# Loading the first expert group inside the mix stage, splitting b1 in halves, running one early gelu, and building z in place

**Profiler page.** The page is one execution under the profiler, slowest core; times in us unless marked ns, Lnnn a source line. Parts: engine busy times, 40 slices in busy tenths (PEclk is TensorE's granted clock), DMA queues, the critical chain, the costliest instruction groups (busy, mean ns, idle before and its releaser), DMA issues. The chain is left out here.

```text
span 2216.2 us, 41391 instructions
## 1 busy us (share of the span) xinstructions
PE 2060.4 (93%) x14952; PEld 1723.7 (78%) x14952; DVE 1590.0 (72%) x3464; ACT 1139.2 (51%) x2299; POOL 977.4 (44%) x1451
## 2 busy tenths in 40 slices
PE   6999967999999999879995999999999999999996
PEld 5777754776667676658884989889989998998895
DVE  6676746999999999837883566666666666666665
ACT  4434332666666666646663444444444544444443
POOL 3555532999999999978770000000000000000001
PEclk9999985999999999979996999999999999999999
DMA  6555457545454445138876011111111112111101
GB/s 208 182 180 183 152 183 165 137 110 136 111 135 113 134 113 150 48 122 301 310 268 184 1 58 53 58 58 53 53 58 58 34 39 58 53 58 58 53 20 34
DMA packets 145404, 248.26 MB, mean 112 GB/s; under 512 B 18224, under 2 KB 70512, under 8 KB 145072
## 3 DMA queue, kind: packets, MB, share of 16 engines
q1 hardware_dynamic: 135984, 220.45, 33.8%
q10 hardware_dynamic: 9216, 25.17, 2.9%
HBM read 146.31 MB, written 96.63 MB: 110 GB/s over the span
## 5 line engine op out<-in xcount | busy, mean ns | idle before, releaser
L645 POOL TENSOR_TENSOR b_p_lo<-b_prob 128x512 f16<-128x512 f32 (+3 forms) x736 | 594.2, 845 | 52.0 <-ACT b_prob L670 52.0
L670 ACT ACTIVATE b_prob<-b_ps_second 128x512 f32<-128x512 f32 (+3 forms) x768 | 376.0, 490 | 181.6 <-PE b_ps_second L787 154.0
L1493 ACT ACTIVATE k_raw<-e_ps_h,e_b_sb 128x256 f32<-128x256 f32 x512 | 240.7, 470 | 423.8 <-PE e_ps_h L1622 423.7
L1610 PEld LDWEIGHTS e_ps_h<-k_w,f_w 128*128 128x128 f32 x3072 | 403.4, 189 | 36.0 <-issue 12.0
L1610 PE MATMUL e_ps_h<-k_w,f_w 128*128 128x256 f32 x3072 | 409.8, 283 | 12.2 <-DMA e_z_lo<-zm_tiles 11.6
L1643 PE MATMUL e_ps_y<-f_w,e_h_hi 128*128 128x512 f32 x1024 | 362.8, 395 | 0.0
L787 PE MATMUL b_ps_second<-b_qT,b_kT 128*128 128x512 f32 (+3 forms) x768 | 327.3, 427 | 8.3 <-DMA b_qT<-b_stage 8.0
L1543 DVE TENSOR_TENSOR k_raw<-k_raw,k_x_in 128x256 f32<-128x256 f32 x256 | 107.9, 421 | 307.7 <-ACT k_raw L1493 307.7
L94 POOL TENSOR_TENSOR e_coef<-e_mean_var,k_norm_consts 128x1 f32<-128x1 f32 x32 | 8.7, 272 | 719.0 <-DVE e_mean_var L1580 719.0
L1502 ACT ACTIVATE e_h_hi<-k_raw 128x256 fp32r<-128x256 f32 (+1 forms) x512 | 266.4, 520 | 84.9 <-DVE k_raw L1545 84.9
L801 PEld LDWEIGHTS b_ps_ctx<-b_v,b_prob 128*128 128x128 bf16 x2304 | 183.5, 98 | 155.4 <-POOL b_p_lo L645 62.5
(11 more groups left out here) (152 smaller groups left out, 3572.9 us busy)
## 6 DMA issues: line engine op xcount, KB each, us to landing
qk_cols<-a_qk_sb SPq DMA_DIRECT2D x128, 256.0 KB
b_qT<-qk_cols SPq DMA_DIRECT2D x192, 128.0 KB, 3.1
b_kT<-qk_cols SPq DMA_DIRECT2D x192, 128.0 KB, 3.5
xnT_tiles<-c_xnT ACTq DMA_DIRECT2D x32, 512.0 KB, 4.2
k_w<-xnT_tiles SPq DMA_DIRECT2D x16, 1024.0 KB, 5.2
v_rows<-a_v_sb SPq DMA_DIRECT2D x32, 388.0 KB, 5.8
b_v<-v_rows SPq DMA_DIRECT2D x16, 776.0 KB, 4.8
a_x_sb<-x SPq DMA_DIRECT2D x16, 512.0 KB, 5.7
```

What stands on the lines that cost most here:

```text
L645: nc.gpsimd.tensor_tensor(p_lo[:, r, :w], prob[:, r, :w], high_half(r)[:, :w], ALU.subtract).then_inc(lo_by_pool, 1)
L670: nc.scalar.activation(prob[:, n % RP, :w], ps_second[:, n % SB, :w], ACT.Exp, scale=SCALE).then_inc(exp_ready, 1)
L1493: nc.scalar.activation(h[:, f % 2, k], ps_h[:, bank(t, f), 0:G], ACT.Gelu_apprx_tanh, bias=b1_sb[:, f:f + 1]).then_inc((h0_ready, h1_ready ...
L1610: nc.tensor.matmul(ps_h[:, b, 0:G], wts.w1[:, w_, c, cols], xT[:, u, :, x_, c], start=first, stop=False, skip_group_check=True)
```

**Starting point.**

| what | value |
|---|---|
| time, median of 3 runs | 2217.09 us (2216.33 to 2217.59) |
| profiled execution | 2218.14 us, span 2216.2 us |
| PE, DVE, ACT, POOL busy over the span | 93%, 72%, 51%, 44% |
| 1160.0 to 1192.7 us (end of the mix) | PE busy 19.52 of 32.70 us, granted clock 0.60, DMA share 0.54 |
| 1192.7 to 1212.5 us (start of the experts) | PE busy 5.88 of 19.80 us, granted clock 0.67, DMA share 0.88 |
| 1212.5 to 1218.6 us | PE busy 6.10 of 6.10 us, granted clock 0.61 |
| 1218.6 to 1300.0 us | PE busy 81.40 of 81.40 us, granted clock 1.00, DMA share 0.10 |

**Reference program.**

```python
x = x + layernorm(attention(layernorm(x)))        # x: 4 x 1024 x 512, 16 heads, block mask
# mixture of low-rank experts, N = 4096 rows, D = 512, F = 2048, E = R = 8, top 2
xn = layernorm(x)
probs = softmax(xn @ W_r.T + b_r); w_topk, idx_topk = top_k(probs, 2)
base1 = xn @ W1.T + b1
u1 = einsum('nd,erd->ner', xn, A1)
for k in range(2):
    oh = one_hot(idx_topk[:, k], E)
    z1 = (u1 * oh[:, :, None]).reshape(N, E * R)
    h = gelu(base1 + z1 @ B1_rf * 2.0)            # tanh form
    u2 = einsum('nf,erf->ner', h, A2)
    z2 = (u2 * oh[:, :, None]).reshape(N, E * R)
    y = h @ W2.T + b2 + z2 @ B2_rf * 2.0
    res = res + w_topk[:, k:k+1] * y
x = x + layernorm(res)
```

**Modification.** Group 0's loads and `b1_sb` are issued by SyncE in step 35 of the mix (of -2 to 41), into buffers that the mix no longer reads. B1 is split in two halves, the first of which is enough for `low_rank` in slices 0 to 7. A gelu of one column runs on ScalarE before the wait for A2 and B2. In the mix z lies in the slot of its low part, and ScalarE takes the high part of z before it writes the masks.

```diff
 mix_phase, z:
-        z = s.sb("z", [P, 2, BT, ER])
         zs = s.sb("zs", [P, 2, BT, P], F32R)
+        z = zs[:, :, :, ER:2 * ER].bitcast(F32)
...
 mix_phase, SyncE, step t:
+                if t == NT + 3:
+                    sp.wait_ge(x1_ready, NT)
+                    sp.wait_ge(cT_in_psum, NT)
+                    sp.wait_ge(o_done, NT)
+                    for u in range(2):
+                        sp.wait_ge(xnT_stored[u], 16)
+                        sp.wait_ge(z_stored[u], 16)
+                    sp.wait_ge(wT_stored, 16)
+                    head.load(sp, 0)
...
 mix_phase, ScalarE:
+                    act.wait_ge(z_made, b + 1)
+                    nc.scalar.activation(zs[:, :, :, 0:ER], z, ACT.Copy).then_inc(z_hi, 1)
                     for k, name in enumerate(("twice1", "twice2")):
...
                     last.then_inc(masks_ready, 1)
-                    act.wait_ge(z_made, b + 1)
-                    nc.scalar.activation(zs[:, :, :, 0:ER], z[:], ACT.Copy).then_inc(z_hi, 1)
...
 mix_phase, VectorE, moved_parts:
-                    dve.wait_ge(z_hi, b)
+                    dve.wait_ge(z_in_psum, BT * b)
...
+class ExpertHead:
+    def load(self, sp, n):
+        ER, G, u = self.ER, self.G, n % 2
+        cols, tiles = slice(n * G, (n + 1) * G), slice(n * self.GT, (n + 1) * self.GT)
+        sp.dma_start(self.xT[:, u].rearrange("p t a c k -> p t (a c k)").bitcast(F32),
+                     self.xnT_tiles[tiles].rearrange("t p a c k -> p t (a c k)")).then_inc(self.x_loaded[u], 16)
+        z_hi, z_lo = self.z_hi[:, u], self.z_lo[u]
+        for dst, src in ((z_hi[0:ER], 0), (z_hi[ER:2 * ER], 0), (z_lo[0:ER], ER), (z_lo[ER:2 * ER], ER)):
+            sp.dma_start(dst.rearrange("r t k c -> r t (k c)").bitcast(F32),
+                         self.zm_tiles[tiles, src:src + ER, 0:2].rearrange("t r k c -> r t (k c)")).then_inc(self.z_loaded[u], 16)
+        if n == 0:
+            sp.dma_start(self.b1_sb[:], self.b1_cols).then_inc(self.b1_loaded, 16)
+        for k in range(2):
+            sp.dma_start(self.wk[:, u, k], self.w_rows[k, cols].partition_broadcast(P)).then_inc(self.wk_loaded[u], 16)
...
 expert_phase:
-        SMALL = ((raw, wts.b1[:], wts.b1[ER:2 * ER]),
+        b1_half = [slice(k * wts.F // 2, (k + 1) * wts.F // 2) for k in range(2)]
+        SMALL = ((raw[:, b1_half[0]], wts.b1[:, b1_half[0]], wts.b1[ER:2 * ER, b1_half[0]]),
+                 (raw[:, b1_half[1]], wts.b1[:, b1_half[1]], wts.b1[ER:2 * ER, b1_half[1]]),
...
-        B1, A2, B2 = 1, 3, 4
+        B1, A2, B2 = 2, 4, 5
...
 expert_phase, SyncE, step t:
                 if t.n == 0:
-                    load(t)
                     load_small()
...
+                    else:
+                        sp.wait_ge(small_lo, B2)
+                    head.load(sp, n.n)
...
 expert_phase, ScalarE:
-                if k == 1:
+                if k == 2:
+                    act.wait_ge(head.b1_loaded, 16)
+                    nc.scalar.activation(warm[:], b1_sb[:, 0:1], ACT.Gelu_apprx_tanh)
                     act.wait_ge(small_loaded, 64)
                 nc.scalar.activation(hi, src, ACT.Copy).then_inc(small_hi, 1)
             act.wait_ge(small_lo, B1)
-            act.wait_ge(consts_loaded, 32)
...
 expert_phase, VectorE:
-            dve.wait_ge(consts_loaded, 32)
+            dve.wait_ge(consts_loaded, 16)
...
 expert_phase, TensorE, low_rank:
-                if t.n == 0 and f == 0 and k == 0:
-                    pe.wait_ge(small_lo, B1)
+                if t.n == 0 and k == 0 and f in (0, FT // 2):
+                    pe.wait_ge(small_lo, 1 if f == 0 else B1)
```

More of the change, by code:

```diff
@@ L64, in __init__ @@
         self.id_made, self.norm_consts_made = s.sem("id_made"), s.sem("norm_consts_made")
+        self.waited = s.sem("waited")
 def make_norm_constants(nc, pool, norm_consts, made):
@@ L159, in project_phase @@
         v_stored = s.sems("v_stored", VB)
-        waited = s.sem("waited")
+        waited = consts.waited
         block = s.block()
@@ L853, in written_out, with mix_phase @@
         step(Tile(n, n % unroll, n // unroll, unroll, total))
-def mix_phase(nc, consts, early, ctx_rows, x, b_r, iota8, w1, w2, b1_lora, wts, x1_rows, xnT_tiles, zm_tiles, w_rows, w_sum):
+def mix_phase(nc, consts, early, head, ctx_rows, x, b_r, iota8, w1, w2, b1_lora, wts, x1_rows, xnT_tiles, zm_tiles, w_rows, w_sum):
     N, C = x.shape
@@ L1167, in moved_parts @@
                 if b >= 1:
-                    dve.wait_ge(z_hi, b)
+                    dve.wait_ge(z_in_psum, BT * b)
                 dve.wait_ge(hots_ready, b + 1)
                 for k, name in enumerate(("twice1", "delta")):
-                    last = nc.vector.tensor_tensor(z[:, k].rearrange("p t (e r) -> p (t e) r", r=R), u1[:].rearrange("p t (e r) -> p (t e) r", r=R),
-                                                   small[name][:].rearrange("p t e -> p (t e)").unsqueeze(2).broadcast_to([P, BT * E, R]), ALU.mult)
+                    last = nc.vector.tensor_tensor(z[:, k].rearrange("p t (e r) -> p t e r", r=R), u1[:].rearrange("p t (e r) -> p t e r", r=R),
+                                                   small[name][:].unsqueeze(3).broadcast_to([P, BT, E, R]), ALU.mult)
                 last.then_inc(z_made, 1)
@@ L1176, in moved_low @@
                 dve.wait_ge(z_hi, b + 1)
-                nc.vector.tensor_tensor(zs[:, :, :, ER:2 * ER], z[:], zs[:, :, :, 0:ER].bitcast(F32), ALU.subtract).then_inc(z_ready, 1)
+                nc.vector.tensor_tensor(zs[:, :, :, ER:2 * ER], z, zs[:, :, :, 0:ER].bitcast(F32), ALU.subtract).then_inc(z_ready, 1)
             def step(t):
@@ L1315, in piece, with __init__ @@
         return src, lambda wts, part: wts.w2[:, part, rows].rearrange("p t o -> p (t o)")
+class ExpertHead:
+    def __init__(self, s, early, xnT_tiles, zm_tiles, w_rows, b1_cols):
+        self.G, self.GT, self.ER = 256, 2, zm_tiles.shape[1] // 2
+        self.early, self.xnT_tiles, self.zm_tiles, self.w_rows, self.b1_cols = early, xnT_tiles, zm_tiles, w_rows, b1_cols
+        self.xT = early.w[:].rearrange("p b c o -> p (b c o)").rearrange("p (u t a c k) -> p u t a c k", u=2, t=self.GT, a=2, k=P)
+        self.z_hi = early.ctx_z[:].rearrange("p b o -> p (b o)").rearrange("p (u t k c) -> p u t k c", u=2, t=self.GT, k=2)
+        self.z_lo = [s.sb("z_lo0", [P, self.GT, 2, P], F32R)]
+        self.wk = early.x_in[:].rearrange("p u (k g) -> p u k g", k=2)
+        self.b1_sb = s.sb("b1_sb", list(b1_cols.shape))
+        self.x_loaded, self.z_loaded, self.wk_loaded = s.sems("cols_loaded", 2), s.sems("z_loaded", 2), s.sems("wk_loaded", 2)
+        self.b1_loaded = s.sem("b1_loaded")
+    def load(self, sp, n):
[11 more added lines that the diff above has]
+            sp.dma_start(self.wk[:, u, k], self.w_rows[k, cols].partition_broadcast(P)).then_inc(self.wk_loaded[u], 16)
 class ExpertWeights:
@@ L1330, in small, with expert_phase @@
         self.b2 = s.sb("b2", [P, 2, self.C], F32R)
-def expert_phase(nc, consts, early, wts, xnT_tiles, zm_tiles, w_rows, w_sum, x1_rows, b1_cols, b2_row, a2, b2_lora, out):
+def expert_phase(nc, consts, early, head, wts, zm_tiles, w_sum, x1_rows, b2_row, a2, b2_lora, out):
     N, C = out.shape
@@ L1351, in expert_phase @@
     with Space(nc, "e_") as s:
-        b1_sb = s.sb("b1_sb", [P, FT])
         b2_sb = s.sb("b2_sb", [P, C])
@@ L1355, in expert_phase @@
         raw = early.raw[:].rearrange("p b f -> p (b f)")
-        xT = early.w[:].rearrange("p b c o -> p (b c o)").rearrange("p (u t a c k) -> p u t a c k", u=2, t=GT, a=2, k=P)
-        z_hi = early.ctx_z[:].rearrange("p b o -> p (b o)").rearrange("p (u t k c) -> p u t k c", u=2, t=GT, k=2)
-        z_lo = s.sb("z_lo", [P, 2, GT, 2, P], F32R)
+        xT, z_hi, wk, b1_sb = head.xT, head.z_hi, head.wk, head.b1_sb
+        z_lo = head.z_lo = head.z_lo[:1] + [s.sb("z_lo1", [P, GT, 2, P], F32R)]
+        warm = s.sb("warm", [P, 1])
         masks = early.wr[:].rearrange("p b c r -> p (b c r)")[:, 0:2 * G].bitcast(F32).rearrange("p (t k c) -> p t k c", t=GT, k=2)
         h = raw[:, 0:6 * G].rearrange("p (b k g) -> p b k g", b=2, k=3)
-        wk = early.x_in[:].rearrange("p u (k g) -> p u k g", k=2)
         h_hi = s.sb("h_hi", [P, 2, 3, G], F32R)
@@ L1376, in expert_phase @@
         small_loaded, small_hi, small_lo = s.sem("small_loaded"), s.sem("small_hi"), s.sem("small_lo")
-        x_loaded, z_loaded, wk_loaded = s.sems("x_loaded", 2), s.sems("z_loaded", 2), s.sems("wk_loaded", 2)
+        x_loaded, z_loaded, wk_loaded = head.x_loaded, head.z_loaded, head.wk_loaded
         masks_loaded = s.sem("masks_loaded")
@@ L1413, in _ @@
         def _(sp):
[L1414 to L1424, removed]
             def load_small():
@@ L1430, in load_small @@
                     sp.dma_start(b2_raw[k * ER:(k + 1) * ER], b2_lora).then_inc(small_loaded, 16)
-                sp.dma_start(b1_sb[:], b1_cols).then_inc(consts_loaded, 16)
```

(15 more changed lines are left out.)

**Effect.** The edit saved 0.61% of the run time.

The change took 2204.01 us (median of 4 runs, 2201.51 to 2205.52) against 2217.34 us for the kernel before beside it (4 runs): a ratio of 0.9939 with a 95% interval of 0.9922 to 0.9956. The profiled execution of the change took 2201.51 us, its span is 2199.7 us; it was the shortest of its four runs, and the profiled execution before was 0.8 us above its median, so the two profiles show 3.3 us more gain than the medians.

What follows compares the result with a forecast made beforehand. Behind the meeting the kernel was taken as bound by loads, not TensorE. A restart 9.7 us earlier, less 0.5 us allowed for the mix, with nothing for z's order or the clock, gave 2208 us, range 2204 to 2211.5.

Steps and rivals of the forecast that it cites:

- TensorE is stopped by loads, first by group 0 and then by the first gelu: Start of the experts, kernel before: PE waits 11.62 us for group 0, then 5.89 us for the first gelu.
- The restart hangs on A2 and B2, and they stand behind group 0 in the queue: Start of the experts: TensorE's restart at 1211.12 follows A2 and B2, landing at 1205.39 behind group 0's loads.
- They land near 1199.3 us and the restart is at 1201.4: Start of the experts: A2 and B2, issued first, need 5.2 us plus 1 to 2 us start-up; restart 9.7 us earlier.
- The table load leaves the chain: ScalarE before the first gelu: the 1.28 us table load moves ahead of the wait for A2 and B2.
- B1 in halves is no new limit: Start of the experts: the split B1 is ready near 1195, when the first product ends, so it delays nothing.
- The early load costs the mix 0.5 us: End of the mix: the load's transfers, some 7 us, reach into the next batch's stores; 0.5 us allowed.
- The high part of z first gains nothing: Mix: taking z's high part before the masks saves nothing, since TensorE also waits for the masks behind it.
- The clock is unchanged: TensorE around the restart: PE still idles 2 to 3 us; staying at full speed would save up to 2.5 us more.
- What moves the restart moves the end by as much: Experts behind the restart: TensorE is nearly full to the end, so the 9.7 us earlier restart carries through.
- The strongest way to the other side: End of the mix: load delays the meeting by 7 us, A2 and B2 still land late; about 2222 us, slower 0.02.

**Why the prediction was right in its chain and too small in its sum.**

The main cause of the measured gain is the start of the experts: from the meeting of the phases to the first slice at full clock the kernel before took 25.7 us, the change 14.3 and 14.6 us in two traces. The profiled spans fell by 16.5 and 15.4 us, so this is about 70% of them; the medians fell by 13.3 and 12.8 us (2204.01 against 2217.34 us, and 2204.84 against 2217.61 us). A second cause, 3.8 to 5.0 us in the same traces, lies in the slices behind the start, which became shorter.

By the medians the split is less sure. The kernel without the early load and without the expert part (B1 in halves and the early gelu) took 0.9959 of before, the change 0.9939 and 0.9946: by these, the two parts are worth 3 to 4.5 us, and not the 8 us by which the start is shorter in the traces (14.3 and 14.6 us against 22.6). The same kernel with the two buffers of z's low part exchanged had the same start and rest in its trace and took 0.9983 of before; against it the two parts are worth 8 to 10 us. Kernels differ by some 5 us in ways that start and rest do not show, and single medians do not settle the share. The expert part alone bought nothing that the medians show: without it the kernel took 0.9938 of before.

The forecast was 2208 us, some 9 us less than before, with 2204 as the lower end; the direction was right, the size too small. Step by step:

- **TensorE is stopped by loads, first by group 0 and then by the first gelu.** Right. It waited 11.62 and 5.89 us before; in the change 4.38 us (the wait at the meeting itself) and 2.76 us.
- **The restart hangs on A2 and B2, and they stand behind group 0 in the queue.** Right, and this is the core of the gain. With the early load put back at the start of the experts and all else as changed, A2 and B2 landed 14.4 us after the meeting and TensorE restarted after 16.5 us; with the early load kept and the expert part undone they landed after 6.5 us and the restart came after 10.0 us; with the whole change 5.7 and 7.8 us; before 12.7 and 18.4 us. The Trainium skill's page "DMA: Bandwidth & Descriptors", section "Two DMAs through the same engine are not ordered", says that descriptors within one queue of one engine start in order. The trace agrees in order: the same four loads landed 5.7 us after the meeting as the first in the queue and 12.7 us behind group 0's. The prediction put the delay down to group 0's transfers; most of it is in the issuing: SyncE had issued the last of the four 5.8 us earlier in the change (by 1196.24 instead of 1202.07 us): the 4.2 us of issuing group 0 fell away, and the issues of B2 took 2.50 instead of 4.03 us.
- **They land near 1199.3 us and the restart is at 1201.4.** Close: 1198.41 and 1200.50. The estimate took 5.2 us of transfer and 1 to 2 us to start up; in all it was 5.7 us from the meeting. This is 0.9 us of the missing gain.
- **The table load leaves the chain.** Right: without the one-column gelu the load of 1.28 us stood behind the copies again, and the restart was 1.7 us later, 0.26 us of it because A2 and B2 landed later. The Trainium skill's page "ScalarE activation tables: per-element evaluation and per-set limits", section "What a function is on this engine", gives 1283 ns for such a load; the traces agree with 1.28 us.
- **B1 in halves is no new limit.** Right, and no gain either: with B1 whole, TensorE waited 1.21 us for it and then still 3.55 us for the gelu.
- **The early load costs the mix 0.5 us.** Wrong, it cost nothing: ScalarE waited 3.36 us for a store of z, but it was done at 1182.3, and VectorE handed over the last batch's z only at 1182.4 us. From TensorE's last transpose of the normalised rows, before the early load, to the meeting it took 24.3 to 24.5 us in the four traces with the early load, and 24.4 us in the four without it that have the new z, against 23.9 to 24.0 in the three with the old one. So 0.4 us was lost, but to the new z or the new places. That the phases met at 1192.67 and 1192.27 us against 1192.74 is chance of the phases before: in another trace with the early load they met at 1196.08.
- **The high part of z first gains nothing.** Right: TensorE's last batch of transposes in the mix began at 1184.50 us against 1184.55, now behind the masks.
- **The clock is unchanged.** Mis-sized: from restart to full clock it took 6.46 us at a mean clock of 0.74 instead of 7.33 at 0.59, which saved 0.87 us. The prediction's reason, that TensorE still idles for 2 to 3 us, does not decide it: with an idle time of 4.19 us before the restart (early load undone) the clock was 0.73, with 3.55 us (expert part undone) 0.56. What does is open; both traces of the change have the higher clock, as have five of the nine others.
- **What moves the restart moves the end by as much.** This is the step that failed. It took everything behind the start as fixed, a term of nothing in the sum, and the slices there became shorter: from the first full-clock slice to the end 992.7 and 993.9 us in two traces of the change, against 997.8. The change parts the two buffers of z's low part and puts one of them ahead of the weights, to have it free for the early load. The kernel with these places, the new z in the mix and the held loads of group 1, but without the early load and without the expert part, took 2209.64 us, 0.9959 of before, and its slices behind the start 991.9 us. With the two buffers exchanged in that kernel the short groups of 16 slices (61.0 instead of 61.6 us) moved from the even to the odd groups, with the buffer. Holding the loads of group 1 alone left the slices at 997.9 us. So the new places, with the new z that no run parts from them, are worth 3.8 to 5.0 us in the change's traces, 1.2 to 2.4 of them in short groups that go with the place of z's low part. The mechanism is not shown.
- **A second omission.** The change also holds all of group 1's loads behind the splits. Alone in the kernel before, this took 1.8 us off the restart and 2.8 us off the start, and the time was 2216.44 us against 2220.19. In the change itself ScalarE no longer waits for the second bias, which the hold had brought in earlier, so this is not added to the sum.

The sum, had it been complete, is 10.6 us at the restart, 0.9 us for the clock and 3.8 to 5.0 us in the rest: 15 to 16.5 us, which is what the spans of the two traces show (2199.7 and 2200.8 against 2216.2). The medians fell by 2.6 to 3.2 us less, as most runs of the change were longer than the traced ones; where, no trace shows. Nor do the medians show the early load's full worth: with it alone undone the kernel took 2206.89 us, only 2.9 us above the change, though its start was 8.5 us longer in the trace; 1.8 to 3.0 us of this came back in shorter groups of slices.

The strongest way to the other side, the load holding up the mix's last stores by 7 us, did not happen: those of the first batch behind it took 5.88 us to issue instead of 3.85, those of the last 3.89 instead of 3.84.

**What to carry to other kernels.**

At a change of phase, look at the order of the loads in the queue by what waits for them last: a small load behind a large one lands with the large one, and the large one often fits into a gap of the queue some steps earlier. Check also which loads are issued beside the last one that is needed, and hold them. When a change moves buffers, compare the pace of the untouched loop in both traces before adding up the touched part: a loop of 256 slices turns 0.02 us a slice into 5 us. And where kernels with equal traced parts differ by 5 us in their medians, as here, a step of 3 us is not settled by one pair of them.

**What the runs showed of the hardware that I had not expected.**

The start-to-start time of 256-column matmuls with their weight loads was 113 ns in some runs of twelve, 118 in most, and 120 in a third or more of those of the kernel before and of the one with group 1 held; it was constant within a run of twelve, at the same granted clock of 1.00 (2.4 GHz) and with no wait in the trace. In a short group runs of 113 and of 118 ns alternate slice by slice. With the new places 16 to 64 of 252 runs had 113 ns, in the three traces with the old places none. Which groups kept up the alternation went with the place in SBUF of an operand that only two of the 24 matmuls of a slice read; single runs of 113 ns occur in other groups too. A shift of the weights and the expert tiles by 64 bytes ended the runs of 120 ns. The Trainium skill's page "TensorE: Matmul & The Clock Gate", section "Back-to-back issue gap", gives N / 2.4 + 2.5 ns for the isolated gap, an estimate of 109 ns for 256 columns; the traces lie 4 to 11 ns above it.

The same DMA took very different times to issue: the first of the two loads of B2 held SyncE for 3.15 to 4.39 us in the seven traces where group 0's loads stood in front of it, and for 1.86 to 2.27 us in the four where they had been issued in the mix; the second took 0.60 us in all. Why is not shown.
